# Six layers' stacks, norm scales and masks set up beside a ternary feed-forward stage

### Which function is being tuned?

```python
# part 6: ternary feed-forward
def _bitlinear(x, w_latent):
    scale = clip(mean(abs(w_latent), axis=1, keepdims=True), 1e-05, None)
    tern = clip(round(w_latent / scale), -1.0, 1.0)
    w = w_latent + (tern - w_latent)
    return x @ (w * scale).T
h = _bitlinear(x, w_fc) + gate * (x @ v.T @ fast_b.T @ u.T)
out = _bitlinear(maximum(h, 0.0) ** 2, w_proj)
x = x + out                                   # on layernorm(x)

# part 7: six layers, each self-attention, cross-attention and a GELU feed-forward
def _adaln(x, emb, w, b):
    gb = emb[:, 0, :] @ w.T + b               # the norm's scales, from noise_emb alone
    g, be = split(gb, 2, axis=-1)
    return _ln(x) * (1.0 + g[:, None, :]) + be[:, None, :]
scores = where(mask[:, None, None, :], -inf, q . k / sqrt(8))    # 16 heads of 8
...
```

### What was edited?

A `Stacks` object holds the six layers' stacked tiles, norm scales and two constants, and is allocated ahead of the ternary stage. The ternary stage's block now also does the stage's norm, loads `p6n` and the masks, makes the scales, fills the stacks on GpSimd, makes the two constants there, makes the masks on VectorE and issues 14 row DMAs (two rows of ones per stack by DMA instead of by memset). The rounding works in one tile in place of two, and low-rank steps and the norm's last step stand between its groups. `norm_stage` writes a given destination, which replaces three copy blocks, and takes the scales of part 5 along. Helpers that nothing calls are deleted (left out below).

```diff
-def norm_stage(k, label):
-
-    nc = k.nc
+def norm_stage(k, label, dst=None, gains=None, w=None, b=None):
+
+
+    nc, ps = k.nc, k.ps
+    dst = k.xn if dst is None else dst
     with ExitStack() as ctx:
         st = Steps(k, label, 2, pe=LN_PE.format("x"), act=LN_ACT.format("x"), dve=LN_DVE.format("x"))
+        ga = Steps(k, label + "g", 1, pe="emb", dve="bias one")
+        n = 0 if gains is None else gains.shape[1]
         block = ctx.enter_context(nc.Block())
 
         @block.tensor
         def _(pe):
             ln_pe(k, pe, st, "x", lambda c: k.x[:, c], T, (0, 4), 2, lambda c: None)
+            for j in range(n):
+                mm = nc.tensor.matmul(ps[:, 1, B * j:B * j + B], w[:, j * D:(j + 1) * D], k.cond[:], start=True, stop=True)
+            if n:
+                mm.then_inc(*ga.sem("emb"))
 
         @block.scalar
         def _(act):
...
 
         @block.vector
         def _(dve):
-            ln_dve(k, dve, st, "x", lambda c: k.x[:, c], lambda c: k.xn[:, c], T, (0, 4), 2)
+            ln_dve(k, dve, st, "x", lambda c: k.x[:, c], lambda c: dst[:, c], T, (0, 4), 2)
+            if n:
+                dve.wait_ge(*ga.at("emb"))
+                nc.vector.tensor_tensor(gains[:], ps[:, 1, 0:n * B].rearrange("p (j b) -> p j b", b=B),
+                                        b.unsqueeze(2).broadcast_to([P, n, B]), ALU.add).then_inc(*ga.sem("bias"))
+                dve.wait_ge(*ga.at("bias"))
+                nc.vector.tensor_scalar(gains[:, 0:n:2], gains[:, 0:n:2], 1.0, None, ALU.add).then_inc(*ga.sem("one"))
+                dve.wait_ge(*ga.at("one"))
             for c in range(B):
                 dve.wait_ge(*st.at("x.norm", c))
 
...
-        gains_stage(k, "t2g", w["norm_w"], w["norm_b"], 3, gains)
-        norm_stage(k, "t2n")
-        copy_stage(k, "t2c", k.y, k.xn)
...
+def ternary_stage(k, w, stacks):
...
+        @block.sync
+        def _(sp):
+            qst, kst, kxt = stacks.qst, stacks.kst, stacks.kxt
+            sp.dma_start(mraw[:], k.dram["masks"]).then_inc(masks_in, 16)
+            sp.dma_start(whole[:], k.dram["p6n"]).then_inc(norms_in, 16)
+            sp.wait_ge(masks_made, 1)
+            sp.wait_ge(zeroed, 4)
+            for c in range(B):
+                sp.dma_start(qst[MASK_ROW:MASK_ROW + 1, c], one16[:]).then_inc(rows_in, 16)
+                sp.dma_start(kst[MASK_ROW:MASK_ROW + 1, c], mx[:, c, 0:T]).then_inc(rows_in, 16)
+                sp.dma_start(kxt[MASK_ROW:MASK_ROW + 1, c], mx[:, c, T:T + S]).then_inc(rows_in, 16)
+                for i in range(2):
+                    sp.dma_start(kst[SHIFT_ROW + i:SHIFT_ROW + i + 1, c], one16[:]).then_inc(rows_in, 16)
+                    sp.dma_start(kxt[SHIFT_ROW + i:SHIFT_ROW + i + 1, c], one16[:, 0:S]).then_inc(rows_in, 16)
+            sp.wait_ge(norms_in, 16)
+            sp.wait_ge(rows_in, 16 * 14)
+        @block.gpsimd
+        def _(pool):
+            F = nc.gpsimd.memset
+            F(one16[:], 1.0).then_inc(zeroed, 1)
+            F(stacks.qst[:], 0.0).then_inc(zeroed, 1)
+            F(stacks.kst[:], 0.0).then_inc(zeroed, 1)
+            F(stacks.kxt[:], 0.0).then_inc(zeroed, 1)
+            F(stacks.va[:], 0.0).then_inc(zeroed, 1)
+            F(stacks.vx[:], 0.0).then_inc(zeroed, 1)
+            pool.wait_ge(zeroed, 6)
+            for b in range(2):
+                for v in (stacks.va, stacks.vx):
+                    for c in range(B):
+                        F(v[:, c, :, b, :, 2 * DH3 + b:2 * DH3 + b + 1], 1.0).then_inc(zeroed, 1)
+            nc.gpsimd.tensor_copy(stacks.identb[:], k.ident[:]).then_inc(consts, 1)
+            nc.gpsimd.tensor_tensor(stacks.center[:], k.ident[:], k.mean_w[:], ALU.subtract).then_inc(consts, 1)
+            pool.wait_ge(zeroed, 14)
+            pool.wait_ge(consts, 2)
 
         @block.scalar
         def _(act):
...
                 if g:
                     act.wait_ge(*prep.at(f"abs{g - 1}"))
                 nc.scalar.activation(absw[:, 0:n], a, ACT.Abs, accum_out=asum[:, g:g + 1]).then_inc(*prep.sem(f"abs{g}"))
+            ln_act(k, act, ln, "x", T, (0, 4), 2)
             for j in range(NB):
                 for c in range(B):
                     act.wait_ge(*st.at(f"h{j}", c))
...
         @block.vector
         def _(dve):
             V = nc.vector
+            def ternary(g):
+                a, n = groups[g][2:]
+                q = wq[:, g, 0:n]
+                V.tensor_scalar(q, a, inv[:, g:g + 1], ROUND, ALU.mult, ALU.add).then_inc(*prep.sem(f"r{g}"))
+                dve.wait_ge(*prep.at(f"r{g}"))
+                V.tensor_scalar(q, q, -ROUND, None, ALU.add).then_inc(*prep.sem(f"d{g}"))
+                dve.wait_ge(*prep.at(f"d{g}"))
+                V.tensor_scalar(q, q, 1.0, -1.0, ALU.min, ALU.max).then_inc(*prep.sem(f"c{g}"))
+                dve.wait_ge(*prep.at(f"c{g}"))
+                V.tensor_tensor(q, q, a, ALU.subtract).then_inc(*prep.sem(f"q{g}"))
+                dve.wait_ge(*prep.at(f"q{g}"))
+                V.tensor_tensor(q, q, a, ALU.add).then_inc(*prep.sem(f"s{g}"))
+                dve.wait_ge(*prep.at(f"s{g}"))
+            for c in range(B):
+                dve.wait_ge(*ln.at("x.mean", c))
+                V.tensor_tensor(k.cent[:, c], k.x[:, c], ps[:, 4 * c], ALU.subtract).then_inc(*ln.sem("x.cent", c))
             dve.wait_ge(*prep.at(f"abs{G - 1}"))
             V.tensor_scalar(scale[:, 0:NB], asum[:, 0:NB], 1.0 / D, None, ALU.mult).then_inc(*prep.sem("mean"))
             dve.wait_ge(*prep.at("mean"))
...
             dve.wait_ge(*prep.at("scale"))
             V.reciprocal(inv[:], scale[:]).then_inc(*prep.sem("inv"))
             dve.wait_ge(*prep.at("inv"))
-            for g, (_, _, a, n) in enumerate(groups):
...
+            for g in range(2):
+                ternary(g)
+            for c in range(B):
+                dve.wait_ge(*ln.at("x.rstd", c))
+                V.tensor_tensor(k.xn[:, c], k.cent[:, c], k.rstd[:, c], ALU.mult).then_inc(*ln.sem("x.norm", c))
+            ternary(2)
+            for c in range(B):
+                dve.wait_ge(*st.at("v", c))
+                V.tensor_copy(low[:, c], ps[0:RANK5, 3 * c + 2]).then_inc(*st.sem("vs", c))
+            ternary(3)
+            for c in range(B):
+                dve.wait_ge(*st.at("b", c))
+                V.tensor_scalar(low[:, c], ps[0:RANK5, 3 * c + 2], w["gate"][0:RANK5], None, ALU.mult).then_inc(*st.sem("bs", c))
+            ternary(4)
             for g, (_, _, a, n) in enumerate(groups):
                 ins = V.tensor_scalar(wq[:, g, 0:n], wq[:, g, 0:n], scale[:, g:g + 1], None, ALU.mult)
             ins.then_inc(*prep.sem("scaled"))
...
             V.tensor_copy(fcT[:].rearrange("p j n -> p (j n)"), ps[:, 6]).then_inc(*prep.sem("fcTs"))
             dve.wait_ge(*prep.at("projT"))
             V.tensor_copy(projT[:].rearrange("p j n -> p (j n)"), ps[:, 7]).then_inc(*prep.sem("projTs"))
-            for c in range(B):
-                dve.wait_ge(*st.at("v", c))
-                V.tensor_copy(low[:, c, 0], ps[0:RANK5, 3 * c + 2]).then_inc(*st.sem("vs", c))
-            for c in range(B):
-                dve.wait_ge(*st.at("b", c))
-                V.tensor_scalar(low[:, c, 1], ps[0:RANK5, 3 * c + 2], w["gate"][0:RANK5], None, ALU.mult)\
-                    .then_inc(*st.sem("bs", c))
+            dve.wait_ge(*prep.at("gains"))
+            V.tensor_tensor(stacks.gains[:], ps[:, 1, 0:NG * B].rearrange("p (j b) -> p j b", b=B),
+                            norms["norm_b"].unsqueeze(2).broadcast_to([P, NG, B]), ALU.add).then_inc(*prep.sem("bias"))
+            dve.wait_ge(*prep.at("bias"))
+            V.tensor_scalar(stacks.gains[:, 0:NG:2], stacks.gains[:, 0:NG:2], 1.0, None, ALU.add).then_inc(*prep.sem("one"))
+            dve.wait_ge(masks_in, 16)
+            V.tensor_scalar(mx[:], mraw[:], MASKED, None, ALU.mult).then_inc(masks_made, 1)
             for j in range(NB):
                 for c in range(B):
                     dve.wait_ge(*st.at(f"relu{j}", c))
-                    V.tensor_tensor(h2[:, c, j], h[:, c, j], h[:, c, j], ALU.mult).then_inc(*st.sem(f"sq{j}", c))
+                    V.tensor_tensor(h[:, c, j], h[:, c, j], h[:, c, j], ALU.mult).then_inc(*st.sem(f"sq{j}", c))
             for c in range(B):
                 dve.wait_ge(*st.at("out", c))
                 V.tensor_tensor(k.x[:, c], k.x[:, c], ps[:, 3 * c + 2], ALU.add).then_inc(*st.sem("res", c))
+            dve.wait_ge(*prep.at("one"))
             for c in range(B):
                 dve.wait_ge(*st.at("res", c))
 
         @block.tensor
         def _(pe):
             M = nc.tensor.matmul
+            ln_pe(k, pe, ln, "x", lambda c: k.x[:, c], T, (0, 4), 2, lambda c: None)
+            pe.wait_ge(norms_in, 16)
+            for j in range(NG):
+                mm = M(ps[:, 1, B * j:B * j + B], norms["norm_w"][:, j * D:(j + 1) * D], k.cond[:], start=True, stop=True)
+                if j == NG // 2 or j == NG - 1:
+                    c = int(j == NG - 1)
```

(156 more changed lines are left out.)

### What does the profiler show before the change?

The page is one execution under the profiler, slowest core; times in us unless marked ns, Lnnn a source line. Parts: engine busy times, 40 slices in busy tenths (PEclk is TensorE's granted clock), DMA queues, the critical chain, the costliest instruction groups (busy, mean ns, idle before and its releaser), DMA issues. The chain is left out here.

```text
span 5036.3 us, 83893 instructions
## 1 busy us (share of the span) xinstructions
PE 4251.1 (84%) x25835; PEld 2484.7 (49%) x25896; DVE 2910.0 (58%) x13659; ACT 2290.8 (45%) x6508; POOL 904.4 (18%) x4332
## 2 busy tenths in 40 slices
PE   6677999999999999999876999837888888888686
PEld 2234777777777777777643334212333333233223
DVE  4424666666666666666643544316766666766223
ACT  3212656565656565556511334303455554445421
POOL 0011333333333333333221000041000010000001
PEclk8777999999999999999988999757888888888888
DMA  0000000000000000000001000011111111211000
GB/s 9 10 12 9 2 2 2 2 2 2 2 2 2 2 2 2 2 2 2 5 19 52 1 1 1 7 47 54 54 53 41 52 56 57 66 46 41 13 2 19
DMA packets 48690, 94.74 MB, mean 19 GB/s; under 512 B 11728, under 2 KB 30368, under 8 KB 48000
## 3 DMA queue, kind: packets, MB, share of 16 engines
q1 hardware_dynamic: 48256, 89.53, 5.6%
HBM read 73.25 MB, written 15.39 MB: 18 GB/s over the span
## 5 line engine op out<-in xcount | busy, mean ns | idle before, releaser
L732 PE MATMUL ps<-g_h,w_p 128*128 128x128 f32 x4096 | 918.2, 306 | 0.0
L2182 ACT ACTIVATE t_ex<-ps 128x1024 f32<-128x1024 f32 (+1 forms) x480 | 471.8, 1021 | 570.6 <-PE ps L2129 556.5
L732 PEld LDWEIGHTS ps<-g_h,w_p 128*128 128x128 f32 x4096 | 616.8, 190 | 0.0
L728 PE MATMUL ps<-g_h,w_p 128*128 128x77 f32 x2048 | 456.4, 304 | 173.8 <-DVE g_h L800 137.8
L2277 DVE TENSOR_REDUCE t_ncol<-ps 128x1 f32<-128x512 f32 x768 | 486.5, 685 | 152.8 <-PE ps L2102 152.3
L796 DVE SCALAR_TENSOR_TENSOR g_used<-g_encg,g_e 128x77 f32<-128x77 f32 x3072 | 551.3, 230 | 0.0
L766 ACT ACTIVATE g_th<-ps 128x77 f32<-128x77 f32 x1024 | 241.4, 236 | 527.8 <-PE ps L728 527.8
L728 PEld LDWEIGHTS ps<-g_h,w_p 128*128 128x128 f32 x2048 | 304.5, 188 | 309.5 <-DVE g_h L800 300.7
L747 PE MATMUL ps<-g_th,g_vrep 128*128 128x77 f32 x2048 | 456.6, 305 | 0.5 <-ACT g_th L766 0.5
L842 POOL TENSOR_SCALAR g_z<-g_tzr 128x1 f32<-128x1 f32 x1024 | 194.8, 190 | 1417.0 <-ACT g_tzr L775 1417.0
L805 DVE TENSOR_REDUCE g_ntop<-ps 128x1 f32<-128x77 f32 x1024 | 244.0, 238 | 336.2 <-PE ps L747 335.7
(11 more groups left out here) (417 smaller groups left out, 7165.7 us busy)
## 6 DMA issues: line engine op xcount, KB each, us to landing
t_qst<-t_turn_q SPq DMA_DIRECT2D x288, 96.0 KB
t_kst<-t_turn_k SPq DMA_DIRECT2D x144, 96.0 KB
t_turn_q<-t_part SPq DMA_DIRECT2D x24, 384.0 KB, 2.6
m_wexp<-in_experts SPq DMA_DIRECT2D x29, 192.0 KB, 2.4
t_turn_k<-t_part SPq DMA_DIRECT2D x12, 384.0 KB, 3.3
t_wf<-in_t_wf SPq DMA_DIRECT2D x6, 514.5 KB, 5.9
m_wexp<-in_experts SPq DMA_DIRECT2D x10, 304.0 KB, 2.8
t_wa<-in_t_wa SPq DMA_DIRECT2D x6, 448.0 KB, 3.8
```

The source lines that it names most:

```text
L728: M(att[c], w["att_h"], h[t % 2][:, c:c + 1].broadcast_to([P, S]), start=False, stop=True, skip_group_check=True).then_inc(*st.sem("att", c))
L732: return M(G[c][:, g], weights, h[t % 2][:, c:c + 1].broadcast_to([P, P]), start=False, stop=last, skip_group_check=True)
L2182: A(ex[0:kw, slot[pf, c, l, n]], ps[0:kw, at:at + 2], ACT.Exp, scale=SCALE).then_inc(*st.sem(f"{pf}e{n}", c))
```

### How fast was the old version?

| | |
|---|---|
| median of 3 runs | 5034.82 us (5027.6 to 5034.94) |
| profiled execution | 5038.03 us, its span 5036.3 us |
| busy share of the span | TensorE 84%, VectorE 58%, ScalarE 45%, GpSimd 18% |
| rounding steps of the ternary stage, on VectorE | 3231.15 to 3241.31 us |
| the ternary block's last addition ends | 3291.16 us |
| GpSimd's part of the fill (16 memsets) | 3333.05 to about 3384.6 us |

### What was predicted before the run?

Short blocks follow one another, each costing its slowest engine. Savings of 83.3 and 6.5 us less a 23.5 us ternary-stage delay give 66 us, so 5034.8 - 66 = 4968 us, between 4950 and 4982.

### Did it help?

Faster: a run takes 1.1% less time than it did.

The kernel with the change takes 4976.77 us, median of 4 runs (4974.16 to 4981.66), against 5034.88 us before; the ratio is 0.9889, 95% interval 0.9872 to 0.9906. That is 58.1 us less. The profiled execution took 4977.8 us and has a span of 4976.0 us.

The account below looks back on a forecast made before the run.

Parts of the forecast that it names:

- the hold: Ternary stage: memsets and VectorE's rounding shut each other out, so the rounding crawls until both large memsets end, 28 us in.
- The stretch that was taken out: Between the norm ahead of the six layers and their first matmul: copy, scales' load, products and fill go, saving 83.3 us.
- The blocks of the other parts: Binary stage loses its scales block and a copy block, final stage a copy block: together about 6.5 us saved.
- The rival: Ternary stage: VectorE is not held, only the queue of products delays it, about 7 us; time 4952; no chance given.
- the delay of 23.5 us: Ternary stage: hidden matmuls start at about 54 us after the norm's first matmul, 23.5 us later than before.
- the last piece: Ternary stage, after the second low-rank product: last rounding, scaling, transposes and an eviction take 10 us before the hidden matmuls.
- Slower, by the layers losing 10 us each: Held rounding costs its whole 36 us and six layers, tiles at other addresses, some 10 us each: about 5041 us; chance 0.02.
- its own 28 and 6.4 us: Ternary stage's memsets on GpSimd: both large ones over 28 us in, then three smaller ones taking 6.4 us by elements.

### Why was the prediction right?

**The main cause.** The change made the kernel 58.1 us faster because 84.1 us of short blocks between the ternary stage and the six layers left the path: the copy, the load of the norm scales, their products, and the fill, which alone takes 57.0 us. The blocks saved in parts 5 and 8 add 5.9 us. Against that, 29.6 us came back at once inside the ternary block, ahead of its first hidden matmul (the first product with the rounded weights): 22.1 us because GpSimd's memsets kept VectorE out, and 7.6 us that remain with no memset beside the rounding. With the fill alone put back in its old place the kernel took 5004.3 us, 27.5 more than with the whole change: the fill's 57.0 us were back, and the hold was gone (in the profiled execution about 9 us more came off by TensorE's granted clock, 0.96 in place of 0.50 for 11 us). With the memsets only started after the rounding it took 4952.9 us, 23.9 less.

**The stretch that was taken out: right.** It was read as 83.3 us, from the start of the copy block to the first matmul of the layers; the trace after shows 84.1 us less between the first hidden matmul and that matmul.

**The blocks of the other parts: a little high.** Part 5's scales block with two copy blocks were put at 6.5 us. Part 5 got 4.6 us shorter and part 8 1.3, so 5.9 us. (The third copy block, ahead of the six layers, lies in the 84.1.)

**The hold: right in kind.** The prediction took from one row of before, a cast that began with the first memset and ended with it after 13.79 us, that memsets and VectorE steps on SBUF would shut each other out, and expected the rounding to crawl. The runs show it by dose: with the memsets' length at about 34 us the first held step took 29.93 us; with the two large ones halved 16.28 us, and everything behind came 13.65 us earlier; with none beside it 0.16 us. The rival, that only the scales' products ahead of the second low-rank product delay the stage, by about 7 us, is what remains without the memsets: 38.3 us to the first hidden matmul in place of 30.7, so 7.6 us. That this is so near the 7 is partly luck, as 7.6 is a net figure: both halves of the products (8.27 and 7.41 us) stand ahead of the second low-rank product, and the rounding, which now shares a block with the norm, starts 8.4 us sooner after the norm's first matmul.

The Trainium skill, page "SBUF — State Buffer", section "Who interferes with whom", says that of a GpSimd instruction and a VectorE step in a two-port mode whichever issues first holds the shared port pair for the whole instruction, and that the other fully blocks. The trace agrees where memsets were issued one by one: each held step ended with its memset (13.59, 2.00, 3.54 us). The trace goes further where they were queued back to back: one step was kept out over five of them, 29.93 us.

**The hold: 6.1 us too small.** The term that was off is the delay of 23.5 us (its own 54 less 30.7 is 23.3); it measured 29.6. The sum had the normalized input ready at about 34 us, on the idea that the rounding gets on in the gaps between memsets. It got on in none of them: queued back to back the memsets leave no gap, and all the rounding came after the last one, the input at 38.2 us. Nor is it the queueing alone: with each memset issued only after the end of the one before, the first step passed after 9.91 us, but one or two steps in each gap were all that did, and the first hidden matmul came at 59.4 us in place of 60.4. What counts is the sum of the memsets' lengths. The remainder of the miss is the last piece: from the second low-rank product to the first hidden matmul 10 us were allowed, and 12.2 us passed (3262.47 to 3274.68).

The prediction of 4968 us is 9 us under the measured 4976.8: 6.1 us are this delay, and the rest lies within the spread of 7.5 us between runs of the kernel.

**Slower, by the layers losing 10 us each: no.** The six layers took 1390.4 us after and 1386.0 before, and 1386.9 to 1387.1 us in the three experiments that leave the change's tiles as they are; so there is no loss of that size. The 36 us that this case gave the hold are not added up in the prediction; its own 28 and 6.4 us come to 34.4, and the row of five memsets ran for 33.9.

### What carries over to other kernels?

Work that is hidden beside a stage is not free if it can keep out the engine that bounds the stage. Here a fill of 33.9 us on GpSimd held VectorE's tensor_scalars on SBUF until the last of its five zeroing memsets had ended (29.93 us), while VectorE's steps that read PSUM kept their 0.69 us beside it. Place such a fill beside a stretch where VectorE has little to do, as the hidden matmuls here (21 us less from the norm to the layers, by one wait), or make it shorter by writing the same bytes in wider elements (14 us less). A row of before in which a small step lasts as long as another engine's long one is the warning, also where it cost nothing.

### What did the runs show of the hardware?

- How long VectorE is kept out of a row of queued memsets varies: the same cast beside the same row of memsets was let in after one of them before the change (13.79 us) and after two with the fill put back (27.48 us); in the ternary block with the whole change a step waited for all five, and for one where each memset was issued only after the end of the one before (9.91 us). In the first two cases the memset behind it took 0.7 us longer (14.44 in place of 13.75, 2.84 in place of 2.15). What decides when it is let in stays open.
- The hold works the other way round too. With the memsets after the rounding, GpSimd's cast of 128x128 took 4.72 us beside a run of VectorE's squares, both of whose inputs lie in SBUF; it took 0.29 us with the whole change. The Trainium skill, page "SBUF — State Buffer", section "Who interferes with whom", says that a VectorE instruction with two SBUF inputs contends with GpSimd instructions that read SBUF and not with those that only write; the cast's 4.72 us agrees with the first half. No run here shows the second with a long memset.
- A memset on GpSimd costs by the element and not by the byte: 13.74 us for 16384 bfloat16 and 6.92 us for 8192 float32 per partition. Nor does it cost by the partition: before the change 16384 bfloat16 took 13.75 us on two partitions and on 128.
